# Gated slot attention on one core: w norms taken by transposes, closing statistics moved into the last head, opening loads and gate stores laid out anew

## What was changed

- `w_norms` transposes the four chunks of w into a PSUM bank. ScalarE squares each chunk with a row sum, and GpSimd does the epsilon, the power and the product with beta. The squares of the feature-major tile, the four matmuls with ones and two small VectorE instructions are gone.
- The last state update of a sequence's last block and the product with the zero state of its first chunk are left out.
- The order in the slots of all five queues and the assignment of PSUM banks are new.
- For seven of the eight x blocks, sums, squares and absolute deviations are taken in the last head's slots on ScalarE, with the maximum on VectorE. The last block is done as before. The normalised copy `fy` is gone: ScalarE applies scale and shift on the way into the quantisation. The closing loops are unrolled and double-buffered, the bias enters as two one-row matmuls, and each `add_out` is 128x512.
- The opening loads x first, and the constants in the order of their use. Gate logarithms are 128x2048 activations, stored as one DMA per chunk with 8 KB per partition instead of two with 512-byte runs. The first loads of the main stage are issued ahead of the last block's stores, and its buffers are placed anew; PE and DVE enter the main stage without a wait for the stores.

```diff
-        PJ = (L[0], O, Z[1], L[0])
-        SSA = (Z[0], O, X[0], Z[1])
-        SSB = (Z[1], X[0], X[1], Z[0])
-        QK = L[1]
-        KVT = (X[0], O)
-        UT = (X[1], L[0], X[1], Z[0])
-        SU = (X[0], S, X[1], X[1])
-        SCR = (X[0], L[1], O, L[0])
-        STT, STR, ATR, GT = L[0], O, Z[1], X[1]
-        PPD, PPA, PPB = L[1], L[1], Z[0]
-        OQ, OUT = X[1], (L[1], L[0])
+        PJ = (X[1], X[0], X[1], O)
+        SSA = (X[0], X[1], Z[0], Z[1])
+        SSB = (L[1], L[0], Z[1], O)
+        QK = L[0]
+        KVT = (O, Z[1])
+        UT = (L[0], X[0], L[1], Z[0])
+        SU = (X[1], X[0], S, X[1])
+        SCR = (Z[1], Z[0], X[0], L[0])
+        STT, STR, ATR, GT = O, Z[1], Z[1], Z[0]
+        PPD, PPA, PPB = L[1], X[1], L[0]
+        OQ, OUT = L[1], (X[0], L[1])
+        WT = O
+
+        FTR, FMM, FWB = Z, ((X[0], X[1]), (L[1], O)), L[0]
+        LAST = BLKS - PER_HEAD
 
         xa = sb("xa", [P, CHUNKS, HID])
...
+            def load_x(i):
                 sp.dma_start(xa[:, i * C:(i + 1) * C, :],
                              x_d[i * NT:(i + 1) * NT, :].rearrange("(c p) d -> p c d", p=P)).then_inc(x_in[i], 16)
+
+            load_x(0)
+            for dst, src in ((eye, eye_d), (wf1, wf1_d), (wg1, wg1_d), (wb, wb_d)):
+                sp.dma_start(dst[:], src).then_inc(const_in, 16)
+            load_x(1)
+            sp.dma_start(wf2[:], wf2_d).then_inc(wz_in, 16)
+            load_x(2)
+            for dst, src in ((msum, msum_d), (mask, mask_d), (nw, nw_d)):
+                sp.dma_start(dst[:], src).then_inc(late_in, 16)
+            for i in range(3, BLOCKS):
...
+            sp.dma_start(fw[:], fw_d.rearrange("(a p) d -> p a d", p=P)).then_inc(f_in, 16)
+            def load_weights(h):
+
...
             for i in range(BLOCKS):
+                if i == BLOCKS - 1:
+                    for k in range(2):
+                        sp.wait_ge(pr_st[k], 32)
+                        sp.wait_ge(pr_sg[k], C * 16)
+                    load_wh(0)
+                    load_h(0)
+                    load_g(0)
+                    load_h(1)
+                    load_g(1)
                 hold(sp, "sp", pr_hT, 2 * i + 2)
                 sp.dma_start(hT_d[i], hTb[:, i % 2].rearrange("p k n -> p (k n)")).then_inc(pr_st[i % 2], 16)
                 hold(sp, "sp", pr_lowc, 2 * i + 2)
                 sp.dma_start(h1_d[i], low[:, i % 2, 1, :]).then_inc(pr_st[i % 2], 16)
...
                 for c in range(C):
-                    hold(sp, "sp", pr_ln, ZN * i + HQ * (c + 1))
-                    for b in range(2):
-                        hh = H // 2
-                        sp.dma_start(
-                            g_d[b * hh:(b + 1) * hh, i, :, c * P:(c + 1) * P].rearrange("h p m -> p h m"),
-                            zs[:, i % 2, c, b * hh * P:(b + 1) * hh * P].rearrange("p (h m) -> p h m", m=P)
-                        ).then_inc(pr_sg[i % 2], 16)
-            for k in range(2):
...
+                    hold(sp, "sp", pr_ln, C * i + c + 1)
+                    sp.dma_start(g_d[i, :, c, :], zs[:, i % 2, c, :]).then_inc(pr_sg[i % 2], 16)
...
             def w_norms(n):
-                pe.wait_ge(wsq.handle, wsq.at(n, 1))
-                if n > 1:
-                    pe.wait_ge(rsv.handle, rsv.at(n - 2, 2))
-                elif n > 0:
-                    pe.wait_ge(stupd.handle, stupd.at(n - 1, 2))
+                pe.wait_ge(silu.handle, silu.at(n, 1))
+                if n > 0:
+                    pe.wait_ge(skevac.handle, skevac.at(n - 1, 1))
+                else:
+                    pe.wait_ge(pevac.handle, pevac.at(n, 8))
                 for c in range(C):
-                    t = mm(S[:, 256 + c:257 + c], lhsT=ysq[:, c * P:(c + 1) * P], rhs=ones[:], start=True, stop=True)
+                    t = tr(WT[:, c * P:(c + 1) * P], y[:, par(n), 3, c * P:(c + 1) * P], eye[:])
                 t.then_inc(wss.handle, 1)
...
+                last = c == C - 2 and n % UN == UN - 1
                 mm(SU[c][:, 0:256], lhsT=U[:, c, 0:P], rhs=kv[:, c, :], start=True, stop=True
-                   ).then_inc(stps.handle, 1)
+                   ).then_inc(stps.handle, 2 if last else 1)
 
             def state_transposes(n):
...
+                state = c > 0 or n % UN > 0
+                if state:
+                    mm(oc, lhsT=ST[:, par(n), c, P:2 * P], rhs=AE[:, c, INCL:INCL + P], start=True, stop=False)
+                t = mm(oc, lhsT=vc[:, par(n), c, :], rhs=Pn[:, c, :], start=not state, stop=True)
                 if c == C - 1:
                     t.then_inc(ops.handle, 1)
 
             def o_norms(n):
...
+                if 0 <= b < BLKS:
                     states(b, 1)
+                    states(b, 2)
                 if 0 <= c:
                     p_levels_a(c)
-                if a < BLKS:
-                    project(a, 3)
                 if 0 <= b < BLKS:
                     u_transposes(b, 3)
-                    states(b, 2)
                 if a < BLKS:
                     step_sums_b(a, 0)
+                    step_sums_a(a, 0)
                 if 0 <= b < BLKS:
                     scores_in_chunk(b, 0)
+                if a < BLKS:
+                    step_sums_b(a, 1)
+                if 0 <= b < BLKS:
+                    state_transposes(b)
                     scores_in_chunk(b, 1)
-                    state_transposes(b)
+                    scores_in_chunk(b, 2)
+                    scores_from_state(b, 0)
+                    scores_from_state(b, 1)
+                if a < BLKS:
+                    w_norms(a)
+                if 0 <= b < BLKS:
+                    scores_from_state(b, 2)
+                    scores_in_chunk(b, 3)
+                if a < BLKS:
+                    step_sums_a(a, 1)
+                if 0 <= b < BLKS:
+                    scores_from_state(b, 3)
                 if 0 <= c:
                     o_products(c, 0)
+                if a < BLKS:
+                    step_sums_b(a, 2)
+                if 0 <= c:
                     o_products(c, 1)
-                if a < BLKS:
-                    step_sums_a(a, 0)
-                if 0 <= b < BLKS:
-                    scores_from_state(b, 0)
-                if 0 <= c:
                     o_products(c, 2)
                     o_products(c, 3)
-                if 0 <= b < BLKS:
-                    scores_in_chunk(b, 2)
-                    scores_from_state(b, 1)
-                    scores_in_chunk(b, 3)
-                if a < BLKS:
-                    step_sums_b(a, 1)
-                if 0 <= b < BLKS:
-                    scores_from_state(b, 2)
-                    scores_from_state(b, 3)
-                if 0 <= c:
+                if a < BLKS:
+                    step_sums_a(a, 2)
+                    step_sums_b(a, 3)
+                    step_sums_a(a, 3)
+                if 0 <= b < BLKS:
+                    states(b, 3)
+                if 0 <= c:
+                    out_products(c, 0)
                     o_norms(c)
-                    out_products(c, 0)
-                if a < BLKS:
-                    step_sums_b(a, 2)
-                    step_sums_a(a, 1)
-                    step_sums_a(a, 2)
-                if 0 <= c:
                     out_products(c, 1)
                 if a < BLKS:
-                    w_norms(a)
+                    qk_products(a, 0)
...
+            def multiply(i):
+                if i == 0:
+                    pe.wait_ge(f_b, 3)
+                    pe.wait_ge(f_trc, 1)
+                if i > 1:
+                    pe.wait_ge(f_out, 2 * i - 2)
+                pe.wait_ge(f_trc, i + 2)
+                for j in range(2):
+                    dst = FMM[i % 2][j]
+                    for k, w in enumerate((fbh, fbl)):
+                        mm(dst[:], lhsT=msr[0:1, 0:P], rhs=w[:], start=k == 0, stop=False)
+                    for c in range(2):
+                        o = dst[:, c * HID:(c + 1) * HID]
+                        for k in range(KT):
+                            t = mm(o, lhsT=fqT[:, i % 2, 2 * j + c, k, :], rhs=fwT[:, k, :], start=False,
+                                   stop=c == 1 and k == KT - 1)
+                    t.then_inc(f_mm, 1)
+
+            turn_weights()
+            turn(0)
+            for i in range(BLOCKS):
+                if i + 1 < BLOCKS:
+                    turn(i + 1)
+                multiply(i)
...
-                for q in range(ZN):
-                    c, j = q // HQ, q % HQ
-                    act.wait_ge(pr_zc, i * ZN + q + 1)
-                    zz = zs[:, i % 2, c, j * 512:(j + 1) * 512]
-                    fn(zz, zz, ACT.Exp, scale=-1.0).then_inc(pr_exp, 1)
-                for q in range(ZN):
-                    c, j = q // HQ, q % HQ
-                    act.wait_ge(pr_exp, i * ZN + q + 1)
-                    zz = zs[:, i % 2, c, j * 512:(j + 1) * 512]
-                    fn(zz, zz, ACT.Ln, bias=1.0).then_inc(pr_ln, 1)
+                for c in range(C):
```

(234 more changed lines are left out.)

737 lines of the change are left out of this document (367 added, 370 removed).

## The computation

```python
def l2norm(x): return x * jax.lax.rsqrt(jnp.sum(x * x, axis=-1, keepdims=True) + 1e-06)
def short_conv(x, w): ...            # 4 taps along time, then silu
def step(carry, xs):                 # one token of one head
    Sk, Sv = carry
    q_t, k_t, v_t, w_t, g_t, b_t = xs
    gt = jnp.exp(g_t)
    bw = b_t[:, :, None] * w_t
    Sk = Sk * gt[:, :, None, :] + k_t[..., :, None] * bw[:, :, None, :]
    Sv = Sv * gt[..., None] + bw[..., None] * v_t[:, :, None, :]
    s = jnp.einsum('bhd,bhdm->bhm', q_t, Sk) * SCALE
    a = jax.nn.softmax(s, axis=-1)
    o_t = jnp.einsum('bhm,bhmd->bhd', a, Sv)
    return ((Sk, Sv), o_t)
# attention, on h = layernorm(x)
q = short_conv(h @ Wq, cq); k = short_conv(h @ Wk, ck)
v = short_conv(h @ Wv, cv); w = l2norm(short_conv(h @ Ww, cv))
g = jax.nn.log_sigmoid(h @ Wf1 @ Wf2)
beta = jax.nn.sigmoid(h @ Wb)
o = gsa2_scan(q, k, v, w, g, beta)
o = o * jax.lax.rsqrt(jnp.mean(o * o, -1, keepdims=True) + EPS) * norm_w * jax.nn.sigmoid(h @ Wg1 @ Wg2 + bg2)
x = x + o @ Wo
# closing layer, on y = layernorm(x)
amax_x = max|y|; amax_w = max|weight|
x_scale = amax_x / QMAX; w_scale = max(amax_x, amax_w) / QMAX
x = x + fp8(y / x_scale) * x_scale @ (fp8(weight / w_scale) * w_scale).T + bias
```

## The kernel as it stood

| what | value |
| --- | --- |
| median of three runs | 4165.91 us (4165.59 to 4166.99) |
| profiled execution, its own time | 4167.02 us |
| its span | 4165.1 us |
| busy over the span | PE 95%, DVE 90%, ACT 73%, POOL 25% |
| mean granted TensorE clock | 0.974 of full speed |
| 2000 to 2032 us of the main stage | PE busy 32.00 us, DVE 29.91, ACT 25.17, POOL 8.24; clock 1.00 |
| 80 to 100 us of the opening | PE busy 19.39 us, DVE 15.16, ACT 17.95; DMA share 0.82 |
| 200 to 216 us | PE and DVE idle, ACT busy 9.77 us; DMA share 0.99 |
| gate stores | 64 issues of 512 KB, 7.1 us each from issue to landing |
| last o_add of the main stage | from 4010.74 us |
| closing statistics, all 8 blocks | 4011.87 to 4067.13 us |
| closing quantise and multiply | 4070.29 us to the end; clock 0.50 |
| ScalarE activation by width | 128x128 0.293 us, 128x384 0.495 us, 128x512 0.599 us; with a row sum (softmax) 128x128 0.371 us and 0.208 us for the read of the accumulator |
| two passes of one matmul in the chain of waits | `states` 0.43 us, an output product 0.22 us |

### One profiled run, no edit

The page is one execution under the profiler, slowest core; times in us unless marked ns, Lnnn a source line. Parts: engine busy times, 40 slices in busy tenths (PEclk is TensorE's granted clock), DMA queues, the critical chain, the costliest instruction groups (busy, mean ns, idle before and its releaser), DMA issues.

```text
span 4165.1 us, 77564 instructions
## 1 busy us (share of the span) xinstructions
PE 3937.2 (95%) x23940; PEld 3146.8 (76%) x23940; DVE 3763.9 (90%) x7303; ACT 3024.4 (73%) x8219; POOL 1036.5 (25%) x1333
## 2 busy tenths in 40 slices
PE   7879999999999999999999999999999999999932
PEld 3358787887878787887878787888878787888831
DVE  6679999999999999999999999999999999999966
ACT  5967777777777777777777777777777777777710
POOL 0022222223232222223222222223232322223210
PEclk9989999999999999999999999999999999999965
DMA  6821111111101111111111111111101111110101
GB/s 180 239 74 42 38 42 42 39 42 39 42 32 49 38 42 42 39 42 39 42 32 49 34 47 42 39 42 39 42 32 49 32 48 42 39 42 32 35 7 40
DMA packets 187053, 202.51 MB, mean 49 GB/s; under 512 B 54432, under 2 KB 133152, under 8 KB 186528
## 3 DMA queue, kind: packets, MB, share of 16 engines
q1 hardware_dynamic: 186656, 197.60, 15.2%
HBM read 152.45 MB, written 44.04 MB: 47 GB/s over the span
## 4 chain that ended last, share of the span: by engine, by line
PE 88%; DVE 5%; issue 3%; ACT 2%; DMA 1%; SPq 1%; POOL 0%; DVEq 0%; POOLq 0%; ACTq 0%
PE bank L539 19%; PE bank L559 6%; PE bank L814 6%; PE bank L702 5%; PE bank L648 5%; PE bank L669 5%; PE bank L579 5%; PE bank L747 3%; PE bank L783 3%; PE bank L766 3%; PE bank L784 3%; PE bank L700 3%; PE bank L755 3%; PE bank L708 3%; PE bank L601 2%
## 5 line engine op out<-in xcount | busy, mean ns | idle before, releaser
L1251 DVE SCALAR_TENSOR_TENSOR y<-xb,cw,y 128x512 f32<-128x512 f32 x1536 | 1143.6, 752 | 47.9 <-ACT y L970 11.7
L539 PE MATMUL bank<-hT,wh 128*128 128x512 f32 x2048 | 966.6, 595 | 36.1 <-DMA hT<-hT_d 36.1
L1599 POOL TENSOR_TENSOR rr<-r,half 128x4 f32<-128x4 f32 x128 | 176.1, 1376 | 2072.0 <-DVE r L1377 2072.0
L989 ACT ACTIVATE ER<-bank 128x512 f32<-128x512 f32 x512 | 306.9, 599 | 371.8 <-PE bank L559 371.8
L539 PEld LDWEIGHTS bank<-hT,wh 128*128 128x128 f32 x2048 | 351.2, 191 | 284.7 <-issue 284.6
L1306 DVE TENSOR_TENSOR pr<-bank,ER 128x512 f32<-128x512 f32 x512 | 340.7, 686 | 46.9 <-PE bank L708 28.7
L969 ACT ACTIVATE xb<-bank 128x512 f32<-128x512 f32 x512 | 305.8, 597 | 71.4 <-PE bank L539 13.2
L1257 DVE SCALAR_TENSOR_TENSOR y<-th,y 128x512 f32<-128x512 f32 x512 | 349.9, 684 | 0.1
L970 ACT ACTIVATE y<-bank,cw 128x512 f32<-128x512 f32 x512 | 348.9, 681 | 0.0
L648 PEld LDWEIGHTS bank<-eye,EL 128*128 128x128 f32 x2048 | 243.4, 141 | 137.9 <-issue 105.0
L978 ACT ACTIVATE th<-y 128x512 f32<-128x512 f32 x512 | 327.1, 639 | 22.0 <-DVE y L1251 8.5
(11 more groups left out here) (157 smaller groups left out, 10079.3 us busy)
## 6 DMA issues: line engine op xcount, KB each, us to landing
hT<-hT_d SPq DMA_DIRECT2D x128, 512.0 KB, 3.5
g_d<-zs SPq DMA_DIRECT2D x64, 512.0 KB, 7.1
gl<-g_d SPq DMA_DIRECT2D x128, 256.0 KB, 3.7
h<-h_d SPq DMA_DIRECT2D x128, 256.0 KB, 4.0
wh<-in_wqkvw SPq DMA_DIRECT2D x16, 512.0 KB, 5.1
Al<-qc SPq DMA_DIRECT2D x512, 1.0 KB
Pn<-pp SPq DMA_DIRECT2D x512, 1.0 KB
xa<-in_x SPq DMA_DIRECT2D x8, 512.0 KB, 8.9
```

The lines of the kernel that those rows point to most:

```text
L539: t = mm(PJ[i][:], lhsT=wh[:, hp(n), k, ORDER[i], :], rhs=hT[:, par(n), k, :], start=k == 0, stop=k == KT - 1)
L989: fn(ERs[par(n)][:, c, :], SSA[c][:], ACT.Exp, scale=-1.0).then_inc(expR.handle, 1)
L1251: STT(out=y[:, par(n), w, :], in0=xb[:, w, 1 + j:1 + j + NT], scalar=cw[:, hp(n), w, j:j + 1], in1=y[:, par(n), w, :], op0=ALU.mult, op1=A ...
```

## Measured

Run time went down by 1.1%.

The changed kernel took 4121.62 us (median of four runs, 4120.45 to 4121.86) against 4166.45 us before: the ratio is 0.9893 (95% interval 0.9879 to 0.9907), 45 us faster. The forecast was 3995 us, with 3955 to 4050 as its range. The direction was right, and about a quarter of the forecast gain came. With 2% as the bound between faster and same, the change counts as same, to which the forecast gave a chance of 0.01 (faster had 0.95).

What follows compares the result with a forecast made beforehand. The prediction took TensorE (PE) to bound the main stage, with a chain of waits without a gap. Main stage 65, opening 42 and closing 70 us off 4166 gave 3989, plus 6 for stalls: 3995 us, range 3955 to 4050.

Steps and rivals of the forecast that it cites:

- 65 us from the main stage: Main stage: 0.35 us a block less for norms (45 us over 128 blocks) and 20 us of left-out matmuls, 65 us saved.
- The first part: Main stage, w norms: four transposes take 0.44 us of PE where eight passes took 0.79, 0.35 us a block saved.
- the one on VectorE and on the feeding of PE: Main stage: DVE sheds 0.6 us a block, ACT gains about 1.6, both fit in 28.6; new order feeds PE equally well.
- The forecast's slow side: Main stage: new order of banks and slots starves PE by 1.5 us or more a block, 4181 us; chance of slower 0.04.
- What leaves PE's chain is won.: Main stage: PE bounds the kernel, so PE work removed counts in full as time saved, 65 us if fed equally well.
- The last head.: Last head's slots: ACT gains 6.4 us a slot, past the slot's length, about 15 us lost.
- The opening.: Before the main stage: it starts 35 us earlier, x first saves some 5, cheaper loop perhaps 10; less ACT's part, 42 us.
- The closing.: After the main stage: shorter statistics and quantising loop, less about 15 us lost in the last head, net 70 us saved.
- From the first quantising step to the end: Closing's quantising loop: 11.0 us a block falls to about 5.5 of DVE, overlapped, 40 us saved after filling.
- the statistics had been put at 46: Closing: statistics of eight blocks (55 us) shrink to one block's and the leftovers, about 9.
- the 6 us that the forecast had allowed for stalls: Whole kernel: 6 us added to the sum of 3989 for new stalls.

## Review

### Why the prediction was too optimistic

**The main cause.** The forecast took 65 us from the main stage: PE loses 0.51 us of work a block, VectorE sheds 0.6, and the new order feeds PE as before. The first part held: the four transposes take 0.44 us in PE's chain where the four products with ones took 0.79. The step that failed is the one on VectorE and on the feeding of PE, with 78 of the missing 127 us: no cost was set for the work that the new order puts side by side. In the new order GpSimd's product of the diagonal blocks runs beside the convolution taps, both of them reading two tensors in SBUF, and the tap that meets it takes 1.62 us instead of 0.75. VectorE's busy time rose from 27.49 to 27.64 us a block instead of falling to 26.9, and a block took 29.46 us instead of 29.32. With one wait more on GpSimd, which moves the product away from the taps, VectorE was busy 26.82 us, a block took 28.83 us, and the kernel 4045.7 us instead of 4121.6. The forecast for a block had been 28.81 (29.32 less 0.51), so with the meeting gone the main stage's term came out. With the same meeting forced in the kernel before, and nothing else, the time rose from 4166.9 to 4225.3 us, and the long tap stood in the chain of waits.

This is what the Trainium skill states in "GPSIMD Engine Reference", Key points: GpSimd shares its SBUF interfaces with VectorE, with contention for VectorE instructions that have two SBUF inputs. The trace agrees: taps with two SBUF inputs went from 0.752 to 1.62 us, and VectorE's product with one input in PSUM took 1.23 us beside the same GpSimd instruction, against 1.22 on average in the changed kernel, where it stands elsewhere. The forecast's slow side did name an order that starves PE, but priced it as a matter of banks and did not look at what each GpSimd instruction would run beside.

**How it reached PE.** VectorE is not the engine at the end of the chain in the changed kernel. ACT waited 0.8 us a block for VectorE's placement of the P blocks, and PE for ACT's decay behind it; PE was also held before a product whose PSUM bank VectorE's state update frees. With the GpSimd product moved, ACT's wait fell from 54.0 to 5.5 us over 2000 us, PE's wait for the decay from 27.7 to 3.8, and the hold from 29.9 to 2.2. Moving ACT's three copies behind the decays instead made the kernel 11.7 us slower: PE then waited for ACT's copy of the state. How the loss divides between the two ways was not measured.

**"What leaves PE's chain is won."** In the kernel before, with 0.59 us of norm products left out and all else the same, 0.34 us of a typical slot were won and the time fell by 37 us, not 75. The chain then ran through a small VectorE product that had grown from 0.48 to 1.02 us beside another two-input GpSimd instruction. In the changed kernel with the diagonal product moved, 0.49 of the forecast's 0.51 us a block were won. So how much is won depends on what stands close behind PE in that order; a chain without a gap on PE tells that PE is the limit, not how far behind the next chain stands.

**The last head.** The forecast counted ACT's load, 6.4 us a slot, past the slot's length, and gave 15 us of loss. It measured 36.4 us, though ACT was not full (23.89 us busy of 32 between 3900 and 3932). The place counted: 5.2 us of statistics in one run stand ahead of ACT's copies that PE waits for. PE did next to nothing for about 4 us, and after that the granted clock was 0.50, so that matmuls took about twice as long. With the same statistics in three places the last head took 15.2 us more than before, and the kernel took 4104.9 us. That this is the forecast's 15 us is luck: ACT was busy 27.6 us of these 33 us slots and VectorE 30.2, so that ACT's load did not go past the slot's length. What holds these slots was not taken apart by a run.

**The opening.** 42 us were forecast and 23.4 came by the first gate activation. PE did start the first projection at 189.8 instead of 227.2 us, but ACT was at its exponentials and logarithms until 197 us and took the first projection out of PSUM at 199.1 (231.0 before), which is 31.9 us earlier. Of these, 8.5 us are given back between there and the first gate, while the new order fills. No run tells apart what of the 8.5 us is the gate's later place in the new slot and what is waiting.

**The closing.** From the last gate on 75.6 us were saved, where 85 were forecast (the 70 of the forecast without the last head's 15). That this is near is luck in part, for two misses offset each other. From the first quantising step to the end 18.7 us were saved and not 40: the loop takes 7.96 us a block and not 5.5, since VectorE waits for a scaled block that ACT starts only after the transposes' copy, so scaling stayed in series. Ahead of it 56.9 us were saved, where the statistics had been put at 46; 9 us of them lie in the end of the main stage, ahead of the last block's statistics. It had run at a granted clock of 0.50 (3999 to 4012 us in the kernel before) and now ran at 1.00 (4020 to 4033 us); how much of the 9 us is the clock was not tested.

**What is left.** The kernel with both edits, the moved product and the spread statistics, took 4024.5 us, 29.5 above the forecast. By stretches, the opening falls short by 19 us, the closing by 13 and the ordinary blocks by 3, less the 6 us that the forecast had allowed for stalls; the last head came out as forecast, by the luck just named.

### What to carry to other kernels

When a schedule is made anew, put the two-input SBUF instructions of GpSimd in a list and look at what VectorE does beside each: a mean duration of an unedited instruction that moves (752 to 832 ns here) is the sign, and one wait that shifts GpSimd by a few microseconds was worth 76 us. Put work that is added to an engine with free time in short pieces where that engine waits, not in one run ahead of what TensorE needs; TensorE's pause is paid a second time at the lower clock. And a price per microsecond removed from the limiting engine needs the distance to the next chain. Leaving the work out in one run measures what is won, but look in that run too at whether an unedited instruction has become longer.

### What was not expected of the hardware

- The two engines did not share the loss here. One GpSimd product of 1.27 us lengthens VectorE's tap by 0.87 us in the new order and by 1.11 in the old, and is itself not longer (1.33 and 1.27 us on average, 1.32 in the kernel before). GpSimd's copies with one input cost VectorE nothing to be seen: three taps beside them took 2.33 us, three with GpSimd idle 2.32.
- The loss did not go with the size of VectorE's instruction: a product of 128x4 with two SBUF inputs, 0.15 us elsewhere, took 1.01 us beside GpSimd's `gr` and ended with it.
- Some 4 us of near standstill of PE were followed by 6.8 us at 0.50 granted clock in three of the last head's slots.
